# A gated delta-rule attention layer with a ternary feed-forward gate: SiLU as one ScalarE function, taps that read PSUM, other bank homes and orders

## The diff under test

The tanh of SiLU and its product on VectorE become one ScalarE function, for the convolution, the gates and the feed-forward gate. The copy of the projection to SBUF goes; the taps read the PSUM bank, which is therefore free only after the third tap. The inverses are stored in DRAM in another order of axes, and placed by 4 transfers in place of 8. The ring of seven banks gives way to a table with a bank for each use, in which the eighth bank also serves until the output projection begins. Each of the five orders is new. The constants follow the scaling (1e-6 for 4e-6).

```diff
     act="""
+        XT0.0 Zexp.0 Fsum0.0 P0.0 Fsum1.0 Zdec0.0 Fsum2.0 Fsum3.0 P1.0 H0.0 P2.0 H1.0 TK.0 H2.0 P3.0 P4.0 H3.0
+        P5.0 QR0.0 E0.0 E1.0 Zdec1.0 E2.0 E3.0 H4.0 H5.0 P0.1 P1.1 G0.0 Fu0.0 H0.1 TV.0 H1.1 TK.1 Fu1.0 P2.1
+        P3.1 E0.1 E1.1 Fu2.0 E2.1 E3.1 H2.1 Fu3.0 TV.1 QR1.0 G1.0 Fu4.0 Fu5.0 H3.1 P4.1 SQ0.0 P5.1 H4.1 SQ1.0
+        P0.2 H5.1 Fd0.0 H0.2 Fd1.0 SQ0.1 P1.2 TK.2 Lc0.0 Lc1.0 Le0.0 SQ1.1 Le1.0 Lf0.0 E0.2 Rb0.0 Lf1.0 Rd0.0
+        E1.2 QR0.1 E2.2 E3.2 QR1.1 Rb1.0 H1.2 P2.2 P3.2 G0.1 Lc0.1 Lc1.1 Rb2.0 Le0.1 Lf0.1 Rc2.0 Rb0.1 Rb3.0
+        Rd0.1 H2.2 P4.2 H3.2 Rc3.0 H4.2 P5.2 P0.3 H5.2 P1.3 Le1.1 Rb1.1 H0.3 TK.3 QR0.2 E0.3 E1.3 E2.3 Lf1.1
+        E3.3 Rb2.1 SQ0.2 Lc0.2 Lc1.2 QR1.2 G1.1 TV.2 H1.3 P2.3 Le0.2 OT0.0 Rb3.1 Lf0.2 G0.2 G1.2 Rc2.1 TV.3
+        OT1.0 Rb0.2 Rd0.2 QR0.3 Rc3.1 P3.3 Le1.2 Rb1.2 H2.3 Lf1.2 P4.3 Lc0.3 Lc1.3 H3.3 SQ1.2 QR1.3 Le0.3 Le1.3
+        Lf0.3 Rb0.3 Rd0.3 P5.3 Rb2.2 G0.3 H4.3 H5.3 Rb1.3 Lf1.3 OT0.1 Rc2.2 Rb3.2 SQ0.3 OT1.1 Rb2.3 SQ1.3 Rc3.2
+        Rb3.3 Rc2.3 OT0.2 OT1.2 Rc3.3 G1.3 OT0.3 OT1.3""",
...
-    P=("raw", lambda j: j + 1), G=("gate", lambda j: j + 1), GR=("gr", lambda j: 1), TV=("vn", lambda j: 1),
+    P=("conv", lambda j: 3 * j + 3), G=("gate", lambda j: j + 1), GR=("gr", lambda j: 1), TV=("vn", lambda j: 1),
...
+HOME = """
+    010102131041523617042603501460712102760130233536743547307532414150414614745473145105120120121256
+    205205251731421574125621353574262460272602410200465124243232543234363123130430236053151611201100"""
+
+
+def homes():
 
     uses = [(name, j, n, slot) for name, j, n in program("pe") if name in FREED for slot in range(1 + (name == "Fu"))]
-    return uses, {use: at for at, use in enumerate(uses)}
+    digits = [int(d) for d in "".join(HOME.split())]
+    assert len(digits) == len(uses)
+    home, before, last = {}, {}, {}
+    for use, b in zip(uses, digits):
+        home[use], before[use] = b, last.get(b)
+        last[b] = use
+    return home, before, last.get(BANKS)
 
...
-                    sp.dma_start(blkB[p], diag.rearrange("k r t -> k (r t)").unsqueeze(1).to_broadcast([64, 2, 1024])).then_inc(C["dgr"].sem(n), 16)
+                    sp.dma_start(blkB[p], diag.rearrange("k r t -> k (r t)").unsqueeze(0).to_broadcast([2, 64, 1024])).then_inc(C["dgr"].sem(n), 16)
...
                 def store_inverses(n, p, _):
                     wait(sp, C["sub"], n, 2 * STEPS)
-                    wait(sp, C["ur"], n - 1, 8)
-                    sp.dma_start(tri_d, blkU[p]).then_inc(C["tuw"].sem(n), 16)
+                    wait(sp, C["ur"], n - 1, 4)
+                    sp.dma_start(tri_d.rearrange("r p t -> p r t"), blkU[p]).then_inc(C["tuw"].sem(n), 16)
 
...
                     for b in range(4):
-                        for q in range(2):
-                            dst = U[p][32 * b + q:32 * b + 32:2, :].rearrange("p (u t) -> p u t", t=P)[:, :, 32 * b:32 * b + 32]
-                            src = tri_d.rearrange("(b u q) r t -> b q r u t", b=4, q=2)[b, q]
-                            sp.dma_start(dst, src).then_inc(C["ur"].sem(n), 16)
+                        dst = U[p][32 * b:32 * b + 32, :].rearrange("p (u t) -> p u t", t=P)[:, :, 32 * b:32 * b + 32]
+                        src = tri_d.rearrange("r (q b u) t -> b (r q) u t", b=4, q=2)[b]
+                        sp.dma_start(dst, src).then_inc(C["ur"].sem(n), 16)
 
...
+                    if n == 0 and i == 0:
+                        wait_freed(pe, LENT)
...
-                    act.copy(xr[t % 2][:, 0:w], b[:, 0:w])
                     act.activation(cacc[t % 2][:, 0:w - lo], b[:, lo:w], ACT.Identity,
                                    scale=cwt[:, n, t, 3:4]).then_inc(C["raw"].sem(n), 1)
...
-                    act.activation(silu_at(n, t), src, ACT.Tanh, scale=0.5).then_inc(C["th"].sem(n), 1)
-
-                def gate_tanh(n, p, i):
+                    act.activation(silu_at(n, t), src, ACT.Silu).then_inc(C["silu"].sem(n), 1)
+
+                def gate(n, p, i):
                     wait(act, C["gp"], n, i + 1)
                     wait(act, C["fs"], n - 2, i + 1)
-                    act.activation(SG[p][:, i * CW:(i + 1) * CW], bank("G", i, n)[:, :], ACT.Tanh, scale=0.5).then_inc(C["gth"].sem(n), 1)
...
-                def down_tanh(n, p, i):
+                def down_silu(n, p, i):
                     act.wait_ge(f_dn, i + 1)
-                    act.activation(ffn_g[:, i * D:(i + 1) * D], bank("Fd", i, 0)[:, 0:D], ACT.Tanh, scale=0.25).then_inc(f_tg, 1)
+                    act.activation(ffn_g[:, i * D:(i + 1) * D], bank("Fd", i, 0)[:, 0:D], ACT.Silu, scale=0.5).then_inc(f_g, 1)
 
...
+                        b = bank("P", t, n)
                         if t < 2:
-                            a, b = cacc[t % 2][:, d:SEQ], xr[t % 2][:, 0:SEQ - d]
+                            a, b = cacc[t % 2][:, d:SEQ], b[:, 0:SEQ - d]
                         else:
-                            a, b = cacc[t % 2][:, 0:OWN], xr[t % 2][:, HALO - d:HALO - d + OWN]
+                            a, b = cacc[t % 2][:, 0:OWN], b[:, HALO - d:HALO - d + OWN]
                         dve.scalar_tensor_tensor(a, b, cwt[:, n, t, 3 - d:4 - d], a, ALU.mult, ALU.add).then_inc(C["conv"].sem(n), 1)
                     return conv
-
-                def silu(n, p, t):
-                    wait(dve, C["th"], n, t + 1)
-                    w, dst = SEQ if t < 2 else OWN, silu_at(n, t)
-                    src = cacc[t % 2][:, 0:w]
-                    if t >= 2:
-                        src = src.rearrange("p (c t) -> p c t", c=NQ)
-                    dve.scalar_tensor_tensor(dst, dst, 1.0, src, ALU.add, ALU.mult).then_inc(C["silu"].sem(n), 1)
-
-                def gate(n, p, i):
-                    wait(dve, C["gth"], n, i + 1)
-                    g = SG[p][:, i * CW:(i + 1) * CW]
-                    dve.scalar_tensor_tensor(g, g, 1.0, bank("G", i, n)[:, :],
-                                             ALU.add, ALU.mult).then_inc(C["gate"].sem(n), 1)
 
                 def stats_k(n, p, _):
                     wait(dve, C["sk"], n, 1)
...
```

More of the change, by code:

```diff
@@ L78 @@
     pe="""
[L79 to L88, removed]
@@ L89 @@
-        OUT0.2 OUT1.2 OT0.3 OT1.3 OUT0.3 OUT1.3""",
-    act="""
[L91 to L100, removed]
@@ L101 @@
-    dve="""
[L102 to L117, removed]
@@ new lines @@
+        XT0.0 XT1.0 Zlin.0 P0.0 Zsum.0 P1.0 Zrow.0 P2.0 Fsum0.0 P3.0 P4.0 TK.0 P5.0 QR0.0 E0.0 E1.0 G0.0 TV.0
+        GR.0 P0.1 P1.1 E2.0 E3.0 P2.1 QR1.0 Fu0.0 P3.1 TK.1 Fu1.0 E0.1 E1.1 Fu2.0 GR.1 Fu3.0 E2.1 P4.1 E3.1 P5.1
+        P0.2 TV.1 G1.0 Fu4.0 P1.2 Fu5.0 SQ0.0 SQ1.0 QK0.0 Fd0.0 Fd1.0 SQ0.1 QK1.0 TK.2 QR0.1 QR1.1 Lc0.0 Lc1.0
+        Ld0.0 Ld1.0 E0.2 SQ1.1 Le0.0 Le1.0 Lf0.0 P2.2 E1.2 Rb0.0 Lf1.0 Rd0.0 GR.2 Ra1.0 P3.2 P4.2 E2.2 P5.2 E3.2
+        Rb1.0 G0.1 QK0.1 Rd1.0 Lc0.1 Lc1.1 Ra2.0 Ld0.1 Ld1.1 Rb2.0 Le0.1 Rc2.0 Rd2.0 Lf0.1 QR0.2 Ra3.0 QK1.1
@@ new lines @@
+        Rb0.1 Rb3.0 QR1.2 Rd0.1 Rc3.0 P0.3 Ra1.1 Le1.1 P1.3 Rb1.1 QK0.2 QK1.2 Rd1.1 TK.3 SQ0.2 GR.3 Ra2.1 E0.3
+        Lf1.1 E1.3 E2.3 G1.1 E3.3 Rb2.1 P2.3 Rc2.1 TV.2 Rd2.1 Lc0.2 Lc1.2 Ld0.2 Ra3.1 OT0.0 G0.2 Le0.2 Rb3.1
+        Lf0.2 QR0.3 OUT0.0 G1.2 TV.3 OT1.0 Ld1.2 Rb0.2 Rc3.1 Rd0.2 OUT1.0 G0.3 Ra1.2 SQ1.2 P3.3 P4.3 Le1.2 Rb1.2
+        Lf1.2 Rd1.2 Lc0.3 Lc1.3 Ld0.3 Ld1.3 QR1.3 Ra2.2 Le0.3 Le1.3 Lf0.3 P5.3 Rb0.3 Lf1.3 Rd0.3 Rb2.2 OT0.1
+        Ra1.3 Rc2.2 Rb1.3 Rd2.2 QK0.3 Rd1.3 Ra3.2 QK1.3 Ra2.3 SQ0.3 SQ1.3 Rb3.2 OT1.1 Rb2.3 Rc3.2 Rd2.3 Rc2.3
@@ new lines @@
+        OUT0.1 Ra3.3 OUT1.1 Rb3.3 OT0.2 OT1.2 Rc3.3 OUT0.2 OUT1.2 G1.3 OT0.3 OT1.3 OUT0.3 OUT1.3""",
+    act="""
+        XT0.0 Zexp.0 Fsum0.0 P0.0 Fsum1.0 Zdec0.0 Fsum2.0 Fsum3.0 P1.0 H0.0 P2.0 H1.0 TK.0 H2.0 P3.0 P4.0 H3.0
[8 more added lines that the diff above has]
+        Rb3.3 Rc2.3 OT0.2 OT1.2 Rc3.3 G1.3 OT0.3 OT1.3""",
@@ new lines @@
+    dve="""
+        XT1.0 Zlog0.0 Zlog1.0 Ca0.0 Cb0.0 Cc0.0 Zdec0.0 Zsplit.0 Fth.0 Ca1.0 Cb1.0 Cc1.0 Ca2.0 Cb2.0 Cc2.0 SK.0
+        Ca3.0 Cb3.0 Cc3.0 Ca4.0 Cb4.0 Cc4.0 Ca5.0 Cb5.0 Cc5.0 GR.0 BB0.0 BB1.0 BB2.0 BB3.0 Ft0.0 Ft1.0 Ca0.1
+        Cb0.1 Cc0.1 Ca1.1 Cb1.1 Cc1.1 Fu0.0 IV0.0 Ft2.0 IV1.0 IV2.0 IV3.0 Fu1.0 IV4.0 IV5.0 Ca2.1 IV6.0 IV7.0
+        IV8.0 IV9.0 IV10.0 SK.1 IV11.0 Cb2.1 Fu2.0 Cc2.1 Ca3.1 GR.1 Cb3.1 IV12.0 BB0.1 IV13.0 BB1.1 BB2.1 BB3.1
+        IV14.0 IV15.0 IV16.0 IV17.0 IV18.0 IV19.0 IV20.0 IV21.0 Fu3.0 IV22.0 IV23.0 IV24.0 IV25.0 IV26.0 Cc3.1
+        IV27.0 Fu4.0 IV28.0 Fu5.0 IV29.0 Ca4.1 IV30.0 Cb4.1 Cc4.1 SQ0.0 Ca5.1 QK0.0 Cb5.1 Cc5.1 Ca0.2 Cb0.2
+        Cc0.2 SQ1.0 Lt.0 SQ0.1 Ca1.2 SK.2 Ld0.0 Ld1.0 Cb1.2 Cc1.2 QK1.0 Ra1.0 GR.2 SQ1.1 BB0.2 BB1.2 BB2.2 BB3.2
+        Lt.1 Rd1.0 Ca2.2 Cb2.2 Ra2.0 Ld0.1 Ld1.1 Cc2.2 Ca3.2 QK0.1 Rd2.0 Ra3.0 QK1.1 Cb3.2 Cc3.2 Rs2.0 Ca4.2
+        Cb4.2 Cc4.2 Ra1.1 Ca5.2 Cb5.2 Cc5.2 Ca0.3 Rs3.0 Cb0.3 Cc0.3 Ca1.3 QK0.2 Rd1.1 QK1.2 SK.3 Cb1.3 Ra2.1
+        Cc1.3 GR.3 BB0.3 BB1.3 BB2.3 BB3.3 SQ0.2 FN.0 Lt.2 Rd2.1 FS0.0 FS1.0 Ld0.2 Ra3.1 IV0.3 IV1.3 IV2.3 IV3.3
```

(54 more changed lines are left out.)

27 lines of the change are left out of this document (11 added, 16 removed).

## What the kernel has to compute

```python
xn = layernorm(x)                                  # x: 4 x 512 x 256
qkv = silu(causal_depthwise_conv(xn @ qkv_w.T))    # 4 taps; 16 q heads, 4 k and 4 v heads of 128
q, k = l2norm(q) * 128 ** -0.5, l2norm(k)
alpha = exp(log_sigmoid(xn @ gk_w.T) / 16); beta = sigmoid(xn @ b_w.T)
# per token and head: S *= alpha; delta = (v - k S) * beta; S += k^T delta; o = q S
o = o * rsqrt(mean(o * o) + 1e-5) * out_norm_w * silu(xn @ g_w.T)
s = o @ o_w.T
# feed-forward with weights rounded to -1, 0, 1
f = (sigmoid(xn @ q(w1).T) * (xn @ q(w2).T)) @ q(w3).T
out = x + s * silu(f)
```

## Baseline

| what | before |
|---|---|
| median of three runs, slowest core | 276.34 us |
| profiled execution, span of its slowest core | 276.1 us |
| TensorE busy | 218.6 us (79%) |
| VectorE busy | 211.5 us (77%) |
| ScalarE busy | 117.1 us (42%) |
| GpSimd busy | 119.5 us (43%) |
| closing products of SiLU on VectorE, 128x512 tiles of k and v, L972 | 6.1 us in 8 (3.2 + 1.4 + 0.8 + 0.7) |
| closing products of the feed-forward gate, L1166 | 0.8 us in 2 |
| copies of the projections out of PSUM, ScalarE, L787 | 10.7 us in 24 |
| loads of activation tables on ScalarE | 3, of 1283 ns each |
| inverses of group 3 on the chain of waits: store, placing | 211.00 to 214.85 us, 214.85 to 222.51 us |

### Its profile

The page is one execution under the profiler, slowest core; times in us unless marked ns, Lnnn a source line. Parts: engine busy times, 40 slices in busy tenths (PEclk is TensorE's granted clock), DMA queues, the critical chain, the costliest instruction groups (busy, mean ns, idle before and its releaser), DMA issues. The chain is left out here.

```text
span 276.1 us, 4346 instructions; the slowest of 8 cores (269.6 to 276.1 us)
## 1 busy us (share of the span) xinstructions
PE 218.6 (79%) x1413; PEld 160.6 (58%) x1413; DVE 211.5 (77%) x522; ACT 117.1 (42%) x241; POOL 119.5 (43%) x202
## 2 busy tenths in 40 slices
...
GB/s 144 304 317 146 13 98 0 7 114 1 118 111 2 0 48 28 198 44 110 2 4 77 7 17 59 99 58 0 4 76 131 97 2 2 1 1 2 76 78 38
DMA packets 25107, 18.18 MB, mean 66 GB/s; under 512 B 18876, under 2 KB 20860, under 8 KB 25084
## 3 DMA queue, kind: packets, MB, share of 16 engines
...
## 5 line engine op out<-in xcount | busy, mean ns | idle before, releaser
L963 DVE SCALAR_TENSOR_TENSOR cacc<-xr,cwt,cacc 128x256 f32<-128x256 f32 (+3 forms) x72 | 48.2, 677 | 3.3 <-ACT cacc L788 2.5
L540 PE MATMUL bank<-xnT,wt 128*128 128x259 f32 (+1 forms) x96 | 37.4, 531 | 13.4 <-ACT cacc L788 9.1
L540 PEld LDWEIGHTS bank<-xnT,wt 128*128 128x128 f32 x96 | 19.4, 217 | 24.3 <-issue 18.5
L460 POOL TENSOR_TENSOR QT<-QT,er 128x512 f32<-128x512 f32 x8 | 10.3, 1284 | 25.0 <-PE bank L578 14.4
L347 POOL TENSOR_TENSOR blkt<-xall,c 128x126 f32<-128x126 f32 (+22 forms) x31 | 14.3, 461 | 12.6 <-DMA c<-diag 10.4
L787 ACT COPY xr<-bank 128x259 f32<-128x259 f32 (+1 forms) x24 | 10.7, 444 | 15.6 <-PE bank L540 6.0
L347 POOL TENSOR_TENSOR blkt<-blkU,blkB 128x126 f32<-128x126 f32 (+22 forms) x31 | 14.2, 458 | 6.3 <-DMA blkB<-diag 3.9
L615 PE MATMUL bank<-wot,outs 128*128 128x256 f32 x64 | 16.7, 413 | 0.1
L746 PE MATMUL bank<-ffn_low 128*128 128x256 bf16 x72 | 10.7, 316 | 6.5 <-DVE raws L1160 5.7
L804 ACT ACTIVATE QT<-cacc 128x256 f32<-128x256 f32 x16 | 6.6, 416 | 21.1 <-DVE cacc L963 18.3
L551 PE MATMUL bank<-wg,xnT 128*128 128x512 f32 x32 | 15.1, 599 | 0.2 <-DMA wg<-in_wgate 0.2
...
## 6 DMA issues: line engine op xcount, KB each, us to landing
...
```

The source lines that it names most:

```text
L460: pool.tensor_tensor(q, q, er[i][:, :], ALU.mult).then_inc(C["qt"].sem(n), 1)
L540: mm = pe.matmul(bank("P", t, n)[:, 0:SEQ - lo], wt[:, t, kk, :], xnT[:, kk, lo:SEQ], start=(kk == 0), stop=(kk == KD - 1))
L963: dve.scalar_tensor_tensor(a, b, cwt[:, n, t, 3 - d:4 - d], a, ALU.mult, ALU.add).then_inc(C["conv"].sem(n), 1)
```

## On the chip

Run time went up by 5.6%.

| | before | after |
|---|---|---|
| median, slowest core | 276.32 us (4 runs) | 291.36 us (4 runs, 290.59 to 291.97) |
| span of the profiled execution | 276.1 us | 290.2 us |
| ratio after to before, 95% interval | | 1.0564 (1.0488 to 1.064) |

The change made the kernel 5.6% slower. In some executions of any of these kernels the cores of one die took longer at a lower granted clock; medians and their ranges are over all executions, ratios over the undisturbed ones.

The account below looks back on a forecast made before the run. VectorE was taken to set the pace from 40 to 120 and 200 to 230 us, with TensorE the next limit. 276.3 - 12 + 5 + 1 = 270, less 2 for the clock: 268 us, range 260 to 279.

Parts of the forecast that it names:

- the way of the inverses out to DRAM and back: Store and placing of the inverses, per group: four issues fewer save about 2.5 us, slower store loses 2 us.
- The store in 128-byte pieces: Store of the inverses to DRAM, 3.83 us on the chain before: given 2 us more for its small pieces.
- VectorE's relief: VectorE loses about 31 of 211.5 us; 15 us lies where it leads, 12 us counted as gain.
- The closing products: SiLU's last products leave VectorE: 7.7 us narrow tiles, 5.5 gates, 6.1 wide tiles, 0.8 feed-forward gate; 20 us in all.
- the wide taps: Convolution taps on the wide tiles, now reading PSUM: estimated 4 us less on VectorE.
- The narrow taps: Convolution taps on VectorE, 48 times 566 ns: 7 us less by reading PSUM.
- The reason given for the taps: A 128x256 product with one operand in PSUM took 413 ns, so narrow taps reading PSUM should drop from 566 ns.
- table loads: ScalarE's 15 changes between exp and SiLU, 1283 ns each, 19 us: most hides, 5 us charged.
- 2 for the clock: 2 us taken off the whole time for a denser TensorE that keeps its higher clock.
- a charge of 1 us: The convolution holds its PSUM banks through three taps, which the table of banks must make up for: 1 us charged.
- The way to the other side: The 15 loads fall on the chain, costing 19 us against 12 of relief: 282 us; chance of slower 0.22.

## Afterwards

### Why the prediction was wrong

The forecast was 268 us, range 260 to 279, with a chance of 0.70 for faster; the kernel took 291.36 us beside 276.32 us, ratio 1.0564 (1.0488 to 1.064).

**The main cause** is one transfer: the read of the diagonal blocks, 512 KB from DRAM to SBUF, once in each of the four groups. The change swapped two axes of its source, so that the outermost has 2 entries in place of 64. It then took 13.0 to 14.9 us from its issue to the first elimination step; in the kernel before, the data landed after 4.2 to 4.7 us. While it ran, the trace shows a DMA share of 0.11 to 0.13 of the 16 engines, against 0.45 to 0.57 before (other transfers included). With this read cut into two transfers of 64 partitions, and nothing else changed, the kernel took 257.12 us, 34 us less. With it cut into two along the columns, which keeps the outer axis of 2, it took 292.7 us. In the kernel before, with only the transfers of the change taken over, the same axis is worth 23.1 us: 297.37 us with it, 274.31 us with the read cut by partitions. The Trainium skill's page "DMA: Bandwidth & Descriptors", section "Why a DMA increments its semaphore by 16 and not by 1", has the rule that gives 2 engines for the one and 16 for the other. The shares of 0.11 to 0.13 agree with the 2.

**The step that failed**: the forecast closed the transfers with "That is no gain worth counting, and it repeats per group." It had priced only the way of the inverses out to DRAM and back, 2.5 us saved and 2 us lost; the way in, the read of the blocks, was put at nothing without a reason, though its line is in the diff. That missing term was 34 us, and it is on the path because each list of stages is served in order: VectorE, whose next stage was the elimination, stood 9.6 us in front of the first read, GpSimd up to 22.3 us in front of the second; the store of the inverses came later, the weights issued behind it as well, and so the next group. TensorE waited 14.9 us for these weights; with the quick read it still waits 7.0 us, where the new list of the DMA queue has them behind that store and the old one had them ahead of it. Against the kernel with the quick read, the stores of the blocks fell behind by 0, 8, 17 and 24 us from group to group, and the end by 32.

**The terms that came out near.** The transfers on the way out: estimated as no gain; with the read put right, that part of the change on the kernel before took 274.31 us, ratio 0.9937, about 2 us. The store in 128-byte pieces, charged 2 us, took 3.00 us in place of 3.83 on the chain. VectorE's relief: 31 us expected, 33.6 measured (211.5 to 177.9), but partly by luck. The closing products, 20 us, went as counted, and the wide taps gave 3.8 us for the 4 expected. The narrow taps, those of the convolution on tiles of 256 columns, gave 4.3 us in place of 7, and some 5 us came from other instructions, such as products of two SBUF tensors that now took less time.

The reason given for the taps was also another one. The forecast took 413 ns, from an instruction of another kind, as what a narrow tap with one operand in PSUM would take; it took 480. In the kernel before the same taps with both tensors in SBUF took 480 ns too where GpSimd was idle, and 618 on average, up to 3300, where it worked at the same time; the mean of 566 mixes both. In the kernel after they take 480 to 481 ns whether GpSimd works or not.

**The terms that were mis-sized.** Five microseconds were charged for table loads. The 15 loads came as counted, 1283 ns each, and cost nothing that shows: with tanh written in the place of SiLU, which takes them all away, the kernel took 291.54 us beside 291.36, and with the read put right 256.47 us, in its one comparable execution, beside 256.07 to 258.05. ScalarE was busy for 44% of the span, so it had time to spare for them. The page "ScalarE: Activation LUTs", section "What ACT_TABLE_LOAD costs", of the Trainium skill gives 1283 ns for the load and about 1380 ns for a drain beside it, about 2.66 us for a switch. By that price 15 switches would be 40 us of ScalarE's time, an estimate; the trace has 1283 ns for the load and the next function 10 to 20 ns behind it (a load from 31.70 to 32.98 us, SiLU at 33.00), so the drain doesn't show here. The 12 us for VectorE's relief, less 5 and 1, plus 2 for the clock, made 8 us in all. With the read put right, everything but the transfers was worth 17.2 us (274.31 to 257.12), twice as much. How much of the difference is VectorE's relief and how much the new orders and banks, for which the sum had only a charge of 1 us, wasn't tried. The 2 us for the clock did not come in the kernel as changed: the granted clock over the span of the profiled core went from 0.895 to 0.868. With the read put right it was 0.921.

**The way to the other side** that was named, 15 loads on the chain and 282 us, is not what happened: the kernel came out slower for another reason.
